# Eight-core causal attention: x normalised in four lots, sums over V turned in blocks by VectorE, a new order of the maxima, and another split of the row copies

## The chip, the cores and the metric

The kernel runs on the 8 cores of one Trainium2 chip, in two dies (cores 0 to 3 and 4 to 7). The cores exchange nothing. A time is the device time of the slowest core in microseconds (us). TensorE is called PE, VectorE DVE, ScalarE ACT and GpSimd POOL; SP issues DMAs.

## The reference

One layer over x of 2 batches, 1024 tokens and 128 features, with 16 heads of 8 features:

```
xn  = layernorm(x)
Q, K, V = heads(xn @ WQ), heads(xn @ WK), heads(xn @ WV)
score = Q K^T / sqrt(8) + causal mask
score = exp(score - max(score, axis=-1))
out = (score / sum(score)) @ V, heads side by side, @ WO
ffn = bf16(dequant(fp8(bf16(xn) / s_in) @ fp8(kernel / s_k))) + bias
result = x + out + ffn
```

## The kernel before, in words

**Work of a core.** Each core takes 256 queries of one batch (every fourth token) against all 1024 keys. `QT`=2 tiles of 128 are queries, `KT`=8 tiles are keys; tiles 0 and 1 of `xs` are the queries, 2 to 9 the keys. The 16 heads are taken in `NG`=4 groups of `J`=4.

**Head.** x comes in three chunks (`xq`, `xk[0]`, `xk[1]`). DVE takes mean and variance (`bn_stats`, `bn_aggr`), ACT the root (`take_std`), DVE the reciprocal (`take_rstd`) and the normalised tiles `xn`, with POOL taking one key tile. This goes in two lots, tiles 0 to 5 and 6 to 9. PE turns the tiles (`turn_x`, a product with `eye`), ACT copies them out (`take_xnT`), PE multiplies by WQ or WK (`project`), ACT copies to `qk` (`take_qk`; DVE copies the second half of the first key chunk). `q_first` holds the queries of group 0, masked by head.

**Rows.** Groups 1 to 3 use bf16 operands: `qk` is cut into three bf16 parts (`cut_part`, `take_rest`, `take_low`), and DMAs from SP and ACT spread them over rows of `qt` (queries) and `kr` (keys; six term rows for each half of the keys) in `spread_queries` and `spread_keys`. PE may not begin group 1 before the six term rows of the first half of the keys and all query rows are there (`wait_rows`).

**The plan.** PE's steady work is a string of letters, `ORDER`, one letter for an operation; the other engines take their parts in the same order.

- A (`max_scores`): scores of a strip of queries in a PSUM bank of a ring of three; DVE reduces them to maxima (`take_max`). Ten A's make a group. Group 0 runs in fp32 from `qk`, the others in bf16 from `kr`.
- T (`turn_max`): the group's maxima and its query rows are brought to one bank by small products; ACT (groups 0 to 2) or DVE (group 3) copies it to `qz`.
- S (`scores`): scores for the softmax, five steps for a group; ACT takes the exponential to `probs`.
- V (`values`): `probs` times V and a column of ones, summed in `ps_out`; after the fifth step ACT copies it to `raw`.
- O (`turn out`): PE turns `raw` by 128x128 products with `eye`; DVE divides by the sums into `att`.
- D: the fp8 product, whose operands POOL has made by then. x, p, v: turn, projection and V products of the head.

**Tail.** After the last V, ACT copies `raw`, PE turns it, DVE divides, PE turns `att` (all 128 features), ACT copies `attT`, PE multiplies by WO, DVE adds x and the fp8 result, SP stores.

Of the kernel before, what the change touches and what calls it, by code (L numbers as in the profile page):

```python
# [28 lines left out]
H = 16  # L29
# [8 lines left out]
J = 4  # L38
# [44 lines left out]
WARM = 14  # L83


COLS = SQ + S
CHUNKS = [(0, QT), (QT, KT // 2), (QT + KT // 2, KT // 2)]
LOTS = [range(0, QT + KT // 2), range(QT + KT // 2, NT)]

POOL_TILES = [QT + 3]  # L90
CUTS = [slice(128 * first, 128 * (first + tiles)) for first, tiles in CHUNKS]


CONSTS = {}
_at = 0
for _name, _width in (("eye", 128), ("heads", J // 2)):
    CONSTS[_name] = slice(_at, _at + _width)
    _at += _width
NCONST = _at

# [35 lines left out]
def plan():  # L136

    names = {"T": "turn", "S": "scores", "V": "values", "O": "turn out", "D": "dense", "x": "turn x", "p": "project", "v": "project v"}
# [9 lines left out]
UNITS = [op for op in PLAN if op[0] in ("A", "turn", "turn out", "dense")]  # L148
# [5 lines left out]
def layer_kernel(nc, xk, xq, w_in, wf, s_in, s_k, bias, consts_in, bits_in, out):  # L154
    ctx = ExitStack()
    with ctx:
# [7 lines left out]
        consts = sb("consts", [128, NCONST], fp32)  # L164
        bits = sb("bits", [128, 3 * 64], u32)
# [9 lines left out]
        w_sb = sb("w_sb", [128, 4, D], fp32)  # L175
# [14 lines left out]
        raw = sb("raw", [128, NG, SQ], fp32)  # L190
        sums_inverse = sb("sums_inverse", [128, NG, QT, J], fp32)
        att = sb("att", [128, QT, H, DK], fp32)
# [25 lines left out]
        TURN_BANKS = [0, 1, 2]  # L218
        Q_BANK, K_BANKS, K_HALF_BANK, V_BANKS = 3, [0, 1], 6, [7, 3]
        ps_y, ps_attT = ps[:, 0:QT, 0:D], ps[:, QT:2 * QT, 0:128]  # L220

        x_loaded = [sem(f"x_loaded{n}") for n in range(len(CHUNKS))]
        consts_loaded = sem("consts_loaded")
        w_loaded = [sem(f"w_loaded{n}") for n in range(2)]
# [19 lines left out]
        half_projected = sem("half_projected")  # L244
# [3 lines left out]
        qk_half_ready = sem("qk_half_ready")  # L248
# [14 lines left out]
        out_free = sem("out_free")  # L263
        out_turned = sem("out_turned")
        sums_ready = sem("sums_ready")
        att_ready = sem("att_ready")
        att_turned = sem("att_turned")
# [12 lines left out]
        def const(name):  # L280
            return consts[:, CONSTS[name]]

        def proj(n):
            return ps[:, ([Q_BANK] + K_BANKS)[n], 0:CHUNKS[n][1] * 128]

        strip_eye, mask, ident = (bits[:, 64 * n:64 * (n + 1)].bitcast(bf16) for n in range(3))
        vr_heads = vr[:, :, 0:H * VC].rearrange("p t (h e) -> p t h e", h=H)
# [4 lines left out]
        def load_x(eng, n, src):  # L292
            first, tiles = CHUNKS[n]
            eng.dma_start(xs[:, first:first + tiles, :], src).then_inc(x_loaded[n], 16)
# [50 lines left out]
        def _(pool):  # L345


            pool.memset(kr[:].rearrange("p n a t -> p (n a t)").bitcast(fp32), BF16_ONES).then_inc(rows_set, 1)  # L348
# [3 lines left out]
            pool.wait_ge(rstd_ready, 1)  # L352
# [43 lines left out]
            take_rest(0)  # L396
            take_rest(1)
            take_low(0)
# [16 lines left out]
        def _(act):  # L415
            load_x(act, 1, xk[0])
            for n in range(2):
# [530 lines left out]
```

## Time and profile before

| What | Value |
|---|---|
| median of 3 runs (60.79 to 61.29) | 60.92 us |
| profiled execution, device time | 61.01 us |
| its span on the slowest core (core 2); the 8 cores | 59.5 us; 58.6 to 59.5 us |
| busy in that span: PE, DVE, ACT, POOL | 86%, 65%, 55%, 48% |

The span runs from the first to the last instruction of a core, so 1.5 us of the device time lie outside it. The profiled execution is 0.09 us above the median. A PE that is busy is not PE at its peak, since the ends of products are modelled.

### The profile page before, as it was taken

To read this page: it belongs to the slowest core of one execution; us is meant where nothing else is said; L and a number is where in the kernel's file an instruction comes from. 1 tells how busy PE (TensorE), PEld (TensorE's weight loads), DVE (VectorE), ACT (ScalarE), POOL (GpSimd) and SP (SyncE) were. 2 spreads that over 40 slices of the span, in tenths; PEclk is the share of its full clock that TensorE was granted. 3 is DMA by queue.
4 is the path that set the end of the run, shared out by engine and by line. 5 is a ranking of instruction groups with operands and counts; after the bars stand their busy time and mean duration, and the time that the engine had idled before them with its cause. 6 is when DMAs were issued, how large, how long until landed. Compare 5 with 4: busy or idle time off the path is not lost.

```text
span 59.5 us, 2454 instructions; the slowest of 8 cores (58.6 to 59.5 us)
## 1 busy us (share of the span) xinstructions
PE 51.1 (86%) x896; PEld 26.1 (44%) x896; DVE 38.4 (65%) x119; ACT 32.6 (55%) x50; POOL 28.6 (48%) x43
## 2 busy tenths in 40 slices
PE   0999888599998998989999899999979999993720
PEld 0333155232133766736455463465436555551410
DVE  1609595858929668799999499993955712612230
ACT  0090228646170943559944589486969469962300
POOL 4999130465707487778786888887000040000000
PEclk9999999999999999999999999999999999999985
DMA  0298632047572997000000000000000000000003
GB/s 0 52 288 101 213 63 52 4 98 185 140 203 61 248 256 154 0 11 0 0 11 0 6 0 11 0 0 11 0 0 11 0 0 6 11 0 0 0 0 88
DMA packets 4459, 3.40 MB, mean 57 GB/s; under 512 B 992, under 2 KB 4192, under 8 KB 4448
## 3 DMA queue, kind: packets, MB, share of 16 engines
q1 hardware_dynamic: 3008, 1.97, 13.5%
q10 hardware_dynamic: 1440, 1.28, 9.8%
q8 instruction: 7, 0.11, 0.9%
q14 instruction: 4, 0.03, 0.3%
HBM read 1.15 MB, written 0.13 MB: 22 GB/s over the span
## 4 chain that ended last, share of the span: by engine, by line
PE 53%; SPq 13%; DMA 11%; DVE 6%; issue 6%; ACT 5%; DVEq 0%; ACTq 0%
PE ps L838 17%; PE ps L817 11%; PE ps L751 10%; SPq L305 6%; SPq L299 6%; DMA kr<-parts 6%; DMA xs<-xq 5%; PE ps L759 2%; DVE stats L528 2%; DVE xn L290 2%; PE ps L697 2%; PE ps L771 2%; PE ps L795 2%; PE ps L826 2%; PE ps L881 1%
## 5 line engine op out<-in xcount | busy, mean ns | idle before, releaser
L584 DVE TENSOR_REDUCE half_max<-ps 128x1 f32<-128x512 f32 (+1 forms) x32 | 19.7, 651 | 4.8 <-PE ps L759 3.2
L496 ACT ACTIVATE probs<-ps 128x1024 f32<-128x1024 f32 (+1 forms) x20 | 18.2, 938 | 5.9 <-PE ps L826 5.8
L838 PE MATMUL ps<-probs,vr 128*32 128x256 f32 (+7 forms) x256 | 11.4, 293 | 0.1
L751 PE MATMUL ps<-kr,qt 64*32 64x512 bf16 (+3 forms) x144 | 8.0, 330 | 0.4 <-DMA kr<-parts 0.4
L751 PE MATMUL ps<-qk,q_first 64*32 64x512 f32 (+3 forms) x96 | 7.5, 490 | 0.9 <-DVE qk L563 0.7
L817 PE MATMUL ps<-qz,kr 64*128 64x256 bf16 (+7 forms) x128 | 7.4, 225 | 0.5 <-ACT qz L507 0.5
L666 PE MATMUL ps<-idle 128*128 128x512 bf16 x14 | 5.6, 581 | 1.6 <-DVE idle L517 1.6
L759 PE MATMUL ps<-bits 64*32 64x128 bf16 (+1 forms) x96 | 5.8, 234 | 0.3 <-issue 0.3
L838 PEld LDWEIGHTS ps<-probs,vr 128*32 128x32 f32 x256 | 4.8, 109 | 2.8 <-issue 1.4
L389 POOL TENSOR_TENSOR rest<-qk,parts 128x512 f32<-128x512 f32 (+1 forms) x3 | 3.0, 999 | 5.4 <-ACT parts L451 5.4
L817 PEld LDWEIGHTS ps<-qz,kr 64*128 64x128 bf16 x128 | 3.2, 94 | 5.2 <-issue 5.0
L580 DVE TENSOR_REDUCE half_max<-ps 128x2 f32<-128x256 f32 (+1 forms) x8 | 4.4, 555 | 1.2 <-PE ps L759 1.0
L751 PEld LDWEIGHTS ps<-kr,qt 64*32 64x32 bf16 x144 | 2.9, 89 | 3.9 <-issue 2.2
L826 PE MATMUL ps<-bits 64*128 64x128 bf16 (+1 forms) x40 | 4.2, 205 | 0.0
L751 PEld LDWEIGHTS ps<-qk,q_first 64*32 64x32 f32 x96 | 2.2, 105 | 4.2 <-issue 4.0
L666 PEld LDWEIGHTS ps<-idle 128*128 128x128 bf16 x14 | 1.9, 138 | 4.8 <-issue 4.8
L393 POOL TENSOR_TENSOR parts<-rest,parts 128x512 bf16<-128x512 f32 (+1 forms) x3 | 3.0, 994 | 1.9 <-ACT parts L451 1.9
L348 POOL MEMSET kr<- 128x4096 f32 x1 | 3.5, 3511 | 0.4 <-POOLq L885 0.4
L411 POOL TENSOR_TENSOR dense_bias<-dense,bias_sb 128x256 bf16<-128x256 bf16 x1 | 0.7, 667 | 5.9 <-DVE dense L635 5.9
L433 ACT ACTIVATE xnT<-ps 128x512 f32<-128x512 f32 (+1 forms) x3 | 1.6, 526 | 3.5 <-PE ps L676 3.5
L528 DVE BATCH_NORM_STATS2 stats<-xs 128x6 f32<-128x128 f32 x10 | 2.1, 276 | 1.8 <-DMA xs<-xq 1.8
L759 PEld LDWEIGHTS ps<-bits 64*32 64x32 bf16 x96 | 2.6, 92 | 1.3 <-issue 1.2
(89 smaller groups left out, 72.0 us busy)
## 6 DMA issues: line engine op xcount, KB each, us to landing
kr<-parts SPq DMA_DIRECT2D x8, 128.0 KB, 3.3
kr<-parts ACTq DMA_DIRECT2D x4, 128.0 KB, 3.3
xs<-xk ACTq DMA_DIRECT2D x1, 256.0 KB, 3.4
w_sb<-w_in ACTq DMA_DIRECT2D x2, 128.0 KB, 6.0
xs<-xk SPq DMA_DIRECT2D x1, 256.0 KB, 6.1
qt<-parts SPq DMA_DIRECT2D x4, 64.0 KB, 2.0
xs<-xq SPq DMA_DIRECT2D x1, 128.0 KB, 3.2
qt<-parts ACTq DMA_DIRECT2D x2, 64.0 KB, 3.1
```

The costliest lines, as they stand in the source:

```text
L299: eng.dma_start(qt[i:128:8, :, :].rearrange("p a t -> p (a t)"), parts[:, p, 0:SQ]).then_inc(q_loaded, 16)
L305: eng.dma_start(kr[i:128:8, n, :, :].rearrange("p a t -> p (a t)"), parts[:, p, CUTS[n + 1]]).then_inc(k_loaded[n], 16)
L348: pool.memset(kr[:].rearrange("p n a t -> p (n a t)").bitcast(fp32), BF16_ONES).then_inc(rows_set, 1)
L496: act.activation(probs[:, n % P_RING, :].rearrange("p (n c) -> p n c", n=J)[:, :, 0:used], ps_scores[:, n % S_RING, :, :].rearrange("p b ( ...
L580: return dve.tensor_reduce(flat[:, ends[0]:ends[1] + 1:ends[1] - ends[0]], bank[:, 0:2 * 128 * pieces[0][3]].rearrange("p (u k) -> p u k", ...
L584: last = dve.tensor_reduce(flat[:, at:at + 1], bank[:, col:col + 128 * tiles], AX.X, ALU.max, negate=True)
L666: pe.matmul(ps[:, 7, :], idle[:, 0:128], idle[:], start=True, stop=True)
L751: last = pe.matmul(bank[STRIP * n:STRIP * (n + 1), col:col + tiles * 128], queries, keys, start=(m == 0), stop=not masked and m == len(pie ...
L759: last = pe.matmul(diagonals if apart > 128 else diagonals.rearrange("p (u c) -> p u c", u=count), strip_eye[rows, 0:STRIP], mask[rows, :] ...
L817: pe.matmul(banks[:, h, at:at + width(t)], tile_keys(2 * g + a, t)[rows], qz[rows, 2 * g + a, STRIP * t:SQ], start=(at == 0), stop=False, ...
L826: last = pe.matmul(diagonals, mask[rows, :], strip_eye[rows, 0:2 * pieces * STRIP].rearrange("p (a u c) -> p a u c", a=2, u=pieces), start ...
L838: last = pe.matmul(ps_out[32 * j:32 * j + 32, STRIP * t:SQ], vr[:, t, VC * (J * g + j):VC * (J * g + j) + VW], probs[:, n % P_RING, at:at ...
```

## The change

- x is loaded and normalised in four lots (2 query tiles, 2, 2 and 4 key tiles); each lot has its own statistics, root, reciprocal, turn, and projection. `eye` is made by POOL rather than loaded; `bits` moves to SP's queue and holds the head masks; the weights come one matrix a DMA, WO last, from SP. POOL's tile is now the second key tile. Three 256-column products of zeros follow the projections, and the block of such products at the start has 13 in place of 14.
- ACT issues the two middle terms of the first half of the keys, right after it has cut them, instead of SP; some rows of the second half go from ACT to SP.
- O is gone. DVE turns 32x32 blocks (`turn_out`), takes reciprocals, divides, and after the last group turns `divided` back (`turn_back`); the letters F place these steps. WO's rows are put in the order that this gives. One product per query tile ends it (the new O). For the last group DVE reads the sums out of PSUM.
- For group 3 PE no longer adds the query rows in T; DVE adds them (`add_queries`) as it copies.
- The string is new: A's stand ahead of S's and V's by one or two places.

```
 ORDER = (
-    "AAxAApAAAAAAvAAAvTAASAASAASAASVAAVVAASVTVAASAASAASVAAVSAAVST"
-    "VVAASASAASVSVTSDVSVOVSSVOOSVSVVVO"
+    "AAxAApAAAAAAvAAAvTAAASAASAAVSAAVVAAVTASAASVAASAASVAASVASTV"
+    "FAASASAAVVFSSVTSDVSVSVVFSFFSVFFFVSVFVVO"
 )
-WARM = 14
+WARM = 13
+LOTS = [(0, QT), (QT, 2), (QT + 2, 2), (QT + KT // 2, KT // 2)]
-POOL_TILES = [QT + 3]
+POOL_TILES = [QT + 1]
...
             load_x(sp, 0, xq)
-            sp.dma_start(consts[:], consts_in).then_inc(consts_loaded, 16)
-            load_x(sp, 2, xk[1])
+            load_x(sp, 2, xk[0][:, 2:4, :])
+            load_x(sp, 3, xk[1])
+            sp.dma_start(bits[:], bits_in).then_inc(bits_loaded, 16)
...
             spread_keys(sp, 0, 0)
-            spread_keys(sp, 1, 0)
             spread_queries(sp, 2)
             spread_keys(sp, 2, 0)
-            spread_keys(sp, 0, 1, [2])
+            spread_keys(sp, 0, 1, [1, 2])
+            spread_keys(sp, 1, 1, [4])
             spread_keys(sp, 2, 1)
+            sp.dma_start(wo_sb[:], wo_in).then_inc(wo_loaded, 16)
...
+            pool.memset(eye[:], 1.0).then_inc(eye_set, 1)
+            pool.wait_ge(eye_set, 1)
+            pool.affine_select(out=eye[:], in_=eye[:], pattern=[[-1, 128]], compare_op=ALU.is_equal, fill=0.0, base=0,
+                               channel_multiplier=1).then_inc(eye_set, 1)
...
             take_rest(0)
+            take_low(0)
+            pool.wait_ge(xn_ready, NT - len(POOL_TILES))
             take_rest(1)
-            take_low(0)
...
             take_std(0)
+            take_std(1)
+            take_std(2)
             take_xnT(0)
             take_xnT(1)
             take_qk(0)
-            take_std(1)
+            take_xnT(2)
+            take_qk(1)
+            take_std(3)
+            take_qk(2)
             cut_part(0, 0)
-            take_qk(1)
             cut_part(0, 1)
             cut_part(1, 0)
             act.wait_ge(qt_zero, 1)
             spread_queries(act, 1)
-            take_xnT(2)
+            take_xnT(3)
             cut_part(1, 1)
-            take_qk(2)
+            spread_keys(act, 1, 0)
+            take_qk(3)
...
+            def turn_out(g, tile=None):
+                at = part_of(tile)
+                if tile is None:
+                    dve.wait_ge(out_free, g + 1)
+                    source = raw[:, g, :]
+                else:
+                    dve.wait_ge(probs_free, NSTEP * NG)
+                    source = ps_out[:, 32 * at.start:32 * at.stop]
+                dve.transpose(by_query[:, g, at, :].rearrange("p s c -> p (s c)"), source).then_inc(out_turned, 1)
...
+            def turn_back(tile):
+                at = part_of(tile)
+                dve.wait_ge(att_ready, NG + tile)
+                dve.transpose(attT[:, 32 * at.start:32 * at.stop], divided[:, at, :, :].rearrange("p s g d -> p (s g d)")
+                              ).then_inc(attT_ready, 1)
...
+            for take_part in (turn_out, invert_sums, divide):
+                for t in range(QT):
+                    take_part(NG - 1, t)
             for t in range(QT):
...
+                turn_back(t)
...
-                for h in range(2):
+                for h in range(2) if g in TURN_ON_ACT else ():
                     half = slice(HALF * h, HALF * (h + 1))
                     pe.matmul(ps_a[half, u % A_RING, :], ident[:, half],
...
+            def output():
+                wait_bank(len(UNITS))
+                wait_bank(len(UNITS) + 1)
+                pe.wait_ge(wo_loaded, 16)
                 for t in range(QT):
...
+                    pe.wait_ge(attT_ready, t + 1)
+                    pe.matmul(ps_y[t], attT[:, t * 128:(t + 1) * 128], wo_sb[:], start=True, stop=True).then_inc(y_ready, 1)
```

What the change moves, at three places. First PE from the block of zero products to the first A's; `xn` are the tiles to be turned, `w_sb` rows are projections, `q_first` rows are A's of group 0. Before:

```order
L666 MATMUL ps<-idle 128x512 x14
L676 MATMUL ps<-consts,xn 128x128 x6
L690 MATMUL ps<-xnT,w_sb 128x256
L686 MATMUL ps<-xnT,w_sb 128x256
L687 MATMUL ps<-xnT,w_sb 128x256
L751 MATMUL ps<-qk,q_first 32x512 x8
```

The change:

```order
L693 MATMUL ps<-idle 128x512 x13
L703 MATMUL ps<-eye,xn 128x128 x4
L710 MATMUL ps<-xnT,w_sb 128x256
L703 MATMUL ps<-eye,xn 128x128 x2
L710 MATMUL ps<-xnT,w_sb 128x256 x2
L689 MATMUL ps<-idle 128x256 x3
L773 MATMUL ps<-qk,q_first 32x512 x8
```

The queries' projection now stands after four turned tiles instead of six, and the last two key tiles of the first half are turned behind it.

Next PE around the last group's T, where `max_parts` rows are T, `qz` rows S and `probs` rows V, and `raw` rows (before alone) are O. Before, the T and, further on, the first O's:

```order
L771 MATMUL ps<-qt,bits 64x512 x2
L779 MATMUL ps<-bits,max_parts 64x64 x16
...
L838 MATMUL ps<-probs,vr 32x96 x4
L838 MATMUL ps<-probs,vr 32x160 x4
L795 MATMUL ps<-consts,raw 128x128 x2
L838 MATMUL ps<-probs,vr 32x128 x4
...
L838 MATMUL ps<-probs,vr 32x256 x4
L795 MATMUL ps<-consts,raw 128x128 x4
```

The change, at the same T and from the step that ends group 2:

```order
L801 MATMUL ps<-bits,max_parts 64x64 x16
...
L854 MATMUL ps<-probs,vr 32x96 x4
L854 MATMUL ps<-probs,vr 32x160 x4
L854 MATMUL ps<-probs,vr 32x128 x4
L833 MATMUL ps<-qz,kr 128x64 x4
```

The two 512-column products of T and the six 128x128 products of O are no longer there.

Last DVE, from the reductions of group 3 to the final sums. Before, the end of its queue:

```order
L648 TENSOR_TENSOR x_dense<-xs,dense_bias 128x256
L652 RECIPROCAL sums_inverse<-ps 128x4
L654 TENSOR_TENSOR att<-ps,sums_inverse 128x32
L652 RECIPROCAL sums_inverse<-ps 128x4
L654 TENSOR_TENSOR att<-ps,sums_inverse 128x32
L659 TENSOR_TENSOR y<-ps,x_dense 128x128 x2
```

The change, one block turn among the reductions and then the end:

```order
L577 TENSOR_REDUCE half_max<-ps 128x1 x2
L612 STREAM_TRANSPOSE by_query<-raw 128x256
L577 TENSOR_REDUCE half_max<-ps 128x1 x3
...
L612 STREAM_TRANSPOSE by_query<-ps 128x128 x2
L617 RECIPROCAL sums_inverse<-by_query 128x4 x2
L622 TENSOR_TENSOR divided<-by_query,sums_inverse 128x4x8 x2
L629 STREAM_TRANSPOSE attT<-divided 128x128 x2
L682 TENSOR_TENSOR y<-ps,x_dense 128x128 x2
```

DVE has taken over what PE and ACT did between the last V and WO's product, and one of its new turns stands inside the reductions of group 3.

## Rows read from the trace of the kernel before

**Rows 1.** Busy us by stage (PE, PEld, DVE, ACT, POOL), granted clock, DMA share, core 2.

```profile
11.66:22.55 10.89, 10.26 (x134) 4.52 (x135) 7.57 (x21) 5.62 (x10) 6.30 (x7) 1.00 0.67 167
34.00:44.00 10.00, 9.69 (x254) 5.23 (x254) 8.34 (x20) 7.52 (x9) 6.42 (x9) 1.00 0.02 3
```

**Rows 2.** Timeline of the head, core 2 (start, length, engine, line, operation, idle before).

```profile
4.38 1.26 DVE L528 BATCH_NORM_STATS2 stats<-xs 128x6 f32<-128x128 f32 x6 [1.76 <-DMA xs<-xq]
5.74 0.51 DVE L534 BATCH_NORM_AGGREGATE moments<-stats 128x2 f32<-128x6 f32 x6
6.75 0.19 DVE L540 RECIPROCAL rstd<-std 128x6 f32<-128x6 f32 x1 [0.49 <-ACT std L428]
7.05 1.42 DVE L290 TENSOR_SCALAR xn<-xs,moments,rstd 128x128 f32<-128x128 f32 x5
7.14 0.84 POOL L290 TENSOR_SCALAR xn<-xs,moments,rstd 128x128 f32<-128x128 f32 x1 [1.22 <-DVE rstd L540]
8.97 0.67 PE L690 MATMUL ps<-xnT,w_sb 128*128 128x256 f32 x2
9.74 0.39 ACT L441 ACTIVATE qk<-ps 128x256 f32<-128x256 f32 x1
11.09 0.42 DVE L563 COPY qk<-ps 128x256 f32<-128x256 f32 x1 [0.15 <-PE ps L687]
11.66 1.41 PE L751 MATMUL ps<-qk,q_first 64*32 64x512 f32 x16 [0.68 <-DVE qk L563]
```

**Rows 3.** Timeline of SP's DMA issues and of PE's first bf16 A's, core 2.

```profile
10.71 1.90 SPq L299 DMA_DIRECT2D qt<-parts  x3
16.90 1.78 SPq L299 DMA_DIRECT2D qt<-parts  x1
18.77 3.09 SPq L305 DMA_DIRECT2D kr<-parts  x3
22.55 0.74 PE L751 MATMUL ps<-kr,qt 64*32 64x512 bf16 x12 [0.37 <-DMA kr<-parts]
```

**Rows 4.** Busy time by stage again, core 2, one microsecond of the spreading.

```profile
18.00:19.00 1.00, 0.74 (x16) 0.22 (x11) 1.00 (x3) 0.00 (x0) 0.92 (x1) 1.00 0.13 31
```

**Rows 5.** Timeline of PE, core 0, where the same A's begin without a wait.

```profile
22.32 0.61 PE L751 MATMUL ps<-kr,qt 64*32 64x512 bf16 x12
```

**Rows 6.** Chain that ended last, core 2: S, V, T of group 3, O's (start, length).

```profile
28.87 0.33 PE ps L817 x8
31.83 0.57 PE ps L838 x16
45.62 0.34 PE ps L771 x2
48.28 0.37 PE ps L795 x2
50.41 0.59 PE ps L795 x4
```

**Rows 7.** Timeline of DVE, core 2, the first reductions of the last group.

```profile
41.30 1.62 DVE L584 TENSOR_REDUCE half_max<-ps 128x1 f32<-128x384 f32 x3 [0.97 <-PE ps L759]
```

**Rows 8.** Chain that ended last, core 2, the tail after the last V.

```profile
53.73 0.29 ACT raw L489
54.56 0.20 DVE sums_inverse L652
56.01 0.86 PE ps L881 x4
56.96 0.29 DVE y L659
```

**Rows 9.** Busy time by stage, core 3, the products with WO (columns as rows 1).

```profile
55.00:57.00 2.00, 1.20 (x4) 0.93 (x4) 0.58 (x2) 0.28 (x1) 0.00 (x0) 0.53 0.00 0
```

**Rows 10.** Timeline of PE, core 7: the first turned tiles.

```profile
7.70 1.50 PE L676 MATMUL ps<-consts,xn 128*128 128x128 f32 x6 [1.62 <-DVE xn L290]
```

**Rows 11.** Busy time by stage, core 7, the head from there.

```profile
7.50:11.66 4.16, 3.14 (x12) 1.80 (x12) 3.40 (x18) 2.25 (x6) 1.32 (x2) 1.00 0.11 27
```

More of the change, by code:

```diff
@@ L292, in load_x @@
         def load_x(eng, n, src):
-            first, tiles = CHUNKS[n]
+            first, tiles = LOTS[n]
             eng.dma_start(xs[:, first:first + tiles, :], src).then_inc(x_loaded[n], 16)
@@ L425, in take_std @@
             def take_std(n):
-                tiles = slice(LOTS[n].start, LOTS[n].stop)
+                tiles = slice(LOTS[n][0], sum(LOTS[n]))
                 act.wait_ge(var_ready, n + 1)
@@ L520, in _, with take_stats @@
             dve.memset(qt[:].rearrange("p a t -> p (a t)").bitcast(u32), 0).then_inc(qt_zero, 1)
-            def take_stats(tiles):
-                for t in tiles:
-                    for c, (first, _) in enumerate(CHUNKS):
-                        if t == first:
-                            dve.wait_ge(x_loaded[c], 16)
+            def take_stats(n):
+                dve.wait_ge(x_loaded[n], 16)
+                for t in range(LOTS[n][0], sum(LOTS[n])):
                     last = dve.bn_stats(stats[:, t, :], xs[:, t, :])
-                return last
+                last.then_inc(stats_ready, 1)
             def take_moments(n):
                 dve.wait_ge(stats_ready, n + 1)
-                for t in LOTS[n]:
+                for t in range(LOTS[n][0], sum(LOTS[n])):
                     last = dve.bn_aggr(moments[:, t, :], stats[:, t, :])
@@ L609, in _ @@
+            steps_left = []
+            for unit in PLAN:
+                if unit[0] == "finish":
+                    g, third = divmod(unit[1], 3)
+                    (turn_out, invert_sums, divide)[third](g)
+                if unit not in UNIT_AT:
+                    continue
+                u, g = UNIT_AT[unit], unit[1]
                 bank = ps_a[:, u % A_RING, :]
@@ L614, in _ @@
                 if unit[0] == "turn" and g in TURN_ON_ACT:
-                    continue
-                if unit == ("turn out", NG - 1):
                     continue
@@ L658, in _, with keep_warm @@
                 dve.wait_ge(y_ready, t + 1)
-                dve.tensor_tensor(y[:, t, :], ps_y[:, t, :], x_dense[:, t, :], ALU.add).then_inc(y_done, 1)
+                dve.tensor_tensor(y[:, t, :], ps_y[t], x_dense[:, t, :], ALU.add).then_inc(y_done, 1)
         @block.tensor
         def _(pe):
+            def keep_warm(count):
+                for _ in range(count):
+                    pe.matmul(ps[:, A_BANK + A_RING - 1, 0:C // 2], idle[:, 0:128], idle[:, 0:C // 2], start=True, stop=True)
             pe.wait_ge(idle_set, 1)
@@ L668, in turn_x @@
             def turn_x(n):
-                first, tiles = CHUNKS[n]
+                first, tiles = LOTS[n]
                 for i in range(tiles):
@@ L891, in build_program @@
     return nc
-def core_constants(share):
-    import numpy as np
-    c = np.zeros((128, NCONST), np.float32)
-    p = np.arange(128)
-    c[:, CONSTS["eye"]] = np.eye(128)
-    c[:, CONSTS["heads"]] = p[:, None] % PAIRS == np.arange(J // 2)
-    return c
 def core_bits(share):
```

224 lines of the change are left out of this document (94 added, 130 removed).

## The prediction

> **What bounds the kernel now.** I read the stages first, then the timeline of each stage's start and end, then the chain. By stage, PE works for 10.26 us of the 10.89 from the first A to the first bf16 A, and for 9.69 us of ten in the middle, at a granted clock of 1.00 throughout [rows 1]. DVE is the next: 8.34 us of the same ten. So from 11.66 us, where the first A starts [rows 2], to 53.65, just ahead of the copy after the last V [rows 8], the length of PE's queue sets the time, with about 0.3 us of idle time in ten. What can be won lies in four places: an earlier first A, fewer products on PE, PE's few waits, and the tail of 3.6 us between 53.65 and the end of the last addition at 56.96 + 0.29 = 57.25 [rows 8], in which four engines hand one small piece to each other.
>
> **The change part by part.** The sum is made on the profiled execution (61.01, 0.09 above the median), and each gain is then taken off the median of 60.92, since it shifts both alike.
>
> *Head.* Before, six tiles are measured together: statistics for 1.26 us (0.21 each), a gap of 0.10, moments for 0.51 [rows 2], so the last moment stands at 6.25. In three pairs the same work has two more such gaps: 6.45. But ACT takes the roots of the first two pairs meanwhile, so the reciprocal follows at once, and the first normalised tile 0.30 after it (6.75 to 7.05 in rows 2): about 6.77 in place of 7.05. Tiles follow at 1.42 / 5 = 0.28, with one more reciprocal and its gaps (0.3) before the last pair, which ends near 8.4. So the queries are turned 0.28 earlier, about 7.3 to 7.8, and their copy ends near 8.2. Their projection now stands behind four turned tiles instead of six: it starts near 8.37 instead of 8.97, lasts 0.67, and ACT copies it at 9.14 instead of 9.74. PE turns the last pair meanwhile; ACT copies that at 9.42, right behind (two such copies start 0.28 apart), until 9.8. PE projects the pair at 9.95, for 0.67 with its drain; ACT, which has taken the fourth root by then, copies it from 10.67 to 11.05. The first A follows 0.15 later, as it does the DVE copy in rows 2 (11.09 + 0.42 to 11.66): 11.2 against 11.66, a gain of **0.45**. Two queues are moved past. POOL now makes `eye` first: a memset and a select of 128 columns. No row shows the select; POOL's slowest of that width is its normalised tile, 0.84, so the two take between 0.2 and 1.7, and I take 0.8, hidden by the 1.22 in which POOL waited for its tile [rows 2]; at the upper end up to 0.2 is lost. `bits` goes behind the key tiles on SP, and DVE waits for it ahead of `q_first`; a landing up to about 10.4, 0.8 ahead of the first A, costs nothing by my estimate. I take 0.1 to 0.6. The products of zeros lie in PE's wait before the first A (0.68) and cost nothing there.
>
> *Rows of the keys.* SP starts spreading at 10.71 [rows 3], when ACT has cut the queries. In the new order ACT cuts them only after the third projection's copy, near 11.0 to 11.4, so SP starts 0.7 later. Against it two of its nine issues ahead of the last needed one are gone (2 x 0.6, from 1.90 / 3). Net the last row is sent 0.5 earlier, and the first bf16 A is wanted 0.45 earlier. On core 2 PE waited 0.37 for it [rows 3]; on core 0, as on four others of the eight, it did not wait [rows 5]. ACT now issues two DMAs (1.2) ahead of its copy of the second half of the keys; that copy then ends near 17.2 as before, when PE could use it 0.3 sooner, but the A behind it waits for DVE's bank anyway. I take **0.2**, between 0 and 0.37. Weighed against a rule: in the microsecond from 18 to 19, when SP was still at the single issue that took 1.78, the DMA engines were busy for a share of 0.13 only [rows 1, 3, 4], so here issuing, not moving, sets the landing. The Trainium skill, DMA: Bandwidth & Descriptors, section Issuing engines are not separate DMA queues, says that DMAs from several engines run on the same 16 DMA engines, so that splitting them over issuers saves only the time to issue. By that rule read strictly the gain here is nothing, and the sum is 58.1; the row speaks for the gain.
>
> *O and the last T.* The chain holds O's products with 0.37 and 0.59, and T's two wide ones with 0.34 [rows 6]. All stand in PE's queue where PE is the bound: **0.96** and **0.3** (0.8 to 1.0; 0.2 to 0.34, since DVE's copy becomes an addition of the same 512 columns).
>
> *What DVE gets for it.* One block turn and one reciprocal fall among the reductions of group 3. No row shows a block turn; DVE's nearest are a copy of 256 columns out of PSUM, 0.42 [rows 2], and an addition of 128, 0.29 [rows 8]. I take these, one element a cycle; if 4-byte blocks ran at half that rate, 0.7 and 0.45. The covering idle time is the 0.97 before the first reduction of group 3 [rows 7], of which the V that moved ahead of it takes about 0.36: 0.6 is left for 0.42. The other turns come when DVE has no reductions left.
>
> *The order of A's.* The products are the same; only waits change. Going through PE's queue with the durations of the rows (three A's 0.74 without their masks in rows 3, S 0.33 and V 0.57 in rows 6), I find no place in which a bank of the ring or an exponential is late by more than 0.1, and the tightest is group 3's T, whose maxima are ready 0.25 ahead of it. PE's 0.31 idle in the ten middle microseconds [rows 1] may go or double: **0.2**, between -0.4 and 0.4.
>
> *Tail.* Before: 3.6. Now: 0.08 to start; block turns for two query tiles (0.3, the second 0.22 behind); two reciprocals (0.18, from 0.20 in rows 8) and two products of the same size, one tile's step filling the other's wait, with 0.09 for a semaphore where none fills it (56.87 to 56.96 in rows 8); block turns back. The first tile's is done 0.08 + 0.3 + (wait 0.14) + 0.18 + 0.09 + 0.19 + 0.09 + 0.28 = 1.35 after the last V, the second's at 1.55. PE takes 0.15 to start (as in the head), the second product ends 0.5 later (an estimate from the 0.86 of both in rows 8), then 0.09 and 0.29 for the addition: 1.55 + 0.15 + 0.5 + 0.09 + 0.29 = 2.6. Gain 1.0; I take **0.9**, between 0.4 (turns at half rate, four of them partly in a row) and 1.1.
>
> Sum: 0.45 + 0.2 + 0.96 + 0.3 + 0.2 + 0.9 = 3.0, so 60.92 - 3.0 = **57.9**. With all low ends 60.92 - 1.1 = 59.8, with all high ends 60.92 - 3.8 = 57.1.
>
> **The rivals.**
>
> *DVE becomes the bound of group 3.* It is busy 8.34 of ten, and A's stand closer together. If the block turn and the reciprocal (0.6) find no idle time, T of group 3 comes 0.6 later, and everything after it: 57.9 + 0.6 = 58.5. For it: only 0.25 of slack by my count. Against it: the 0.97 in rows 7.
>
> *The head's gain is given back to the rows.* SP's spreading starts 0.7 later; if one more issue takes 1.78 like the one in rows 3, the last row lands 0.7 later than wanted, and PE waits for it on all cores: the first two terms are gone, 58.5 to 58.7. For it: issue times here differ by a factor of three. Against: five of eight cores had no wait.
>
> *The turns aren't cheap.* Block turns at half rate or slower leave the tail 3.2 long, 0.4 saved: 58.4 to 58.6.
>
> *The clock falls in the head (the one that ends slower).* PE has gaps before the first turned tile and between the lots. If the granted clock falls to the lower level of 1.2 GHz there, each microsecond of work that the rows show at 2.4 takes one more; with the gain of 3.0, the change is slower than before once more than 3.0 us of the 10.26 of the first stage [rows 1] run at that level: four would give 61.9. For it: core 3 shows what a fall costs, 1.20 for the products that take 0.86 on core 2, in two microseconds at a mean of 0.53 [rows 8, 9]. Against it: core 7 stood idle for 1.62 ahead of its first turned tile and kept 1.00 afterwards [rows 10, 11], longer than any gap that I expect. The Trainium skill, TensorE: Matmul & The Clock Gate, section Part 1: The HAM clock gate (the "warmup" mystery), has the slow level as the default, which activity releases; by that rule the fall is possible, and no row of the head shows it.
>
> **How the numbers follow.** The forecast (57.1 to 58.3) gets 0.52, DVE as bound 0.12, rows late 0.13, dear turns 0.10, two or more of these at once (59 to 60.9) 0.08, the clock 0.05. About 1% (0.6 us) is what a measurement of this kernel can tell from no change. Only the clock, or mishaps that add up beyond the low end of 59.8, leave that: faster by over 1% (under 60.3) 0.90, within 1% 0.06 (most of the last case and a little of the clock's), slower 0.04. The range 57.0 to 59.6 leaves out the clock, the worst of the pairs and a gain beyond the high ends.
>
> **What would show it.** The first A near 11.2 on a core whose query tiles land at 4.3; no wait, or under 0.2, before the first bf16 A; PE without O's and a stretch from the first A to the last V of 40.3 to 40.8 instead of 42; DVE's block turns at 0.3 and 0.4; from the last V to the last addition 2.6 to 2.8. The prediction is wrong if a block turn takes over 0.6, if PE's row before the first bf16 A or before the last T has a wait of over 0.5, or if the granted clock is under 1.00 before the last V.

## The result and the profile after

| Kernel | median, us | ratio to before, 95% interval |
|---|---|---|
| before | 61.11 (60.79 to 61.31, 4 runs) | 1 |
| changed | 59.05 (58.86 to 59.33, 4 runs) | 0.967 [0.962, 0.972] |

Single executions are now and then disturbed (some core is longer at a lower granted clock): the ratios leave these out and the medians do not, so that in the table of the experiments the medians of copy_first, low_behind and three_lots stand high, with undisturbed executions of 59.25 to 59.70, of 58.80 and 59.23, and of 59.45 and 59.79.

The change saves 2.06 us where 3.0 were forecast. Its profiled execution took 59.33 us of device time, with a span of 57.8 on the slowest core (core 6). I read core 2 as before, on which x lands almost alike (first statistics at 4.44 and 4.38). The stages, as the mean of the eight cores of each profile, are read from the starts and ends of the rows that the prediction used (T from the start of its first `max_parts` product, behind the two wide ones):

| Stage | before | after | difference |
|---|---|---|---|
| first statistics to first A | 7.31 | 7.00 | -0.31 |
| first A to first bf16 A | 10.63 | 10.91 | +0.28 |
| first bf16 A to T of group 0 | 1.99 | 2.12 | +0.13 |
| T of group 0 to T of group 3 | 20.89 | 20.36 | -0.53 |
| T of group 3 to the end of the last V | 7.83 | 7.51 | -0.32 |
| last V to the end of the last addition | 3.76 | 2.69 | -1.07 |
| sum | 52.41 | 50.59 | -1.82 |

The first statistics began 0.23 earlier on average (4.40 to 4.17), which makes up the rest; but that mean goes from 4.02 to 4.59 in the profiles of the variants below, so it isn't shown to come from the change. So 41.3 us of steady work in the middle became 40.9, though about 1.2 us of products had left PE. On core 0, where PE waited for no key row [rows 5], it went from 40.96 only to 40.91.

The same two stages of core 2 as in [rows 1] (busy PE, PEld, DVE, ACT, POOL, granted clock, DMA share):

```profile
11.42:22.43 11.01, 9.59 (x136) 4.49 (x136) 8.45 (x18) 5.56 (x10) 6.09 (x7) 1.00 0.57 150
34.00:44.00 10.00, 9.97 (x268) 5.57 (x264) 9.07 (x24) 7.97 (x12) 7.21 (x10) 1.00 0.01 3
```

PE is idle for 1.42 us of the first stage (0.63 before), and for 0.03 in the ten middle microseconds, where DVE has gone from 8.34 to 9.07. (The two middle windows do not hold the same work, as the changed kernel is ahead by then.) The clock kept 1.00. The head, against [rows 2]:

```profile
4.44 0.49 DVE L518 BATCH_NORM_STATS2 stats<-xs 128x6 f32<-128x128 f32 x2 [1.83 <-DMA xs<-xq]
6.88 0.86 DVE L286 TENSOR_SCALAR xn<-xs,moments,rstd 128x128 f32<-128x128 f32 x3
7.38 1.07 PE L703 MATMUL ps<-eye,xn 128*128 128x128 f32 x4 [1.37 <-DVE xn L286]
8.56 0.67 PE L710 MATMUL ps<-xnT,w_sb 128*128 128x256 f32 x2
10.12 0.67 PE L710 MATMUL ps<-xnT,w_sb 128*128 128x256 f32 x2 [0.25 <-ACT xnT L435]
11.42 1.29 PE L773 MATMUL ps<-qk,q_first 64*32 64x512 f32 x16 [0.30 <-ACT qk L439]
```

Each step is there, from the projection on 0.1 to 0.2 later than forecast. Then ACT's own queue and PE, to the first bf16 A (against [rows 3]; ACTq rows are ACT issuing DMAs):

```profile
12.99 1.49 ACTq L295 DMA_DIRECT2D qt<-parts  x2
14.58 0.60 ACT L435 ACTIVATE xnT<-ps 128x512 f32<-128x512 f32 x1 [1.67 <-issue]
15.33 1.10 PE L710 MATMUL ps<-xnT,w_sb 128*128 128x512 f32 x2 [0.57 <-ACT xnT L435]
15.78 1.33 ACTq L301 DMA_DIRECT2D kr<-parts  x2
17.21 0.60 ACT L439 ACTIVATE qk<-ps 128x512 f32<-128x512 f32 x1 [1.51 <-PE ps L710]
17.95 1.22 PE L773 MATMUL ps<-qk,q_first 64*32 64x512 f32 x12 [0.48 <-ACT qk L439]
22.43 0.61 PE L773 MATMUL ps<-kr,qt 64*32 64x512 bf16 x12
```

PE waits twice, 0.57 and 0.48, for a copy by ACT, and both times ACT is issuing DMAs first (the turned tiles were there at 13.3). The first pair of issues stood at the same place before, and PE did not wait for the copies:

```profile
12.63 1.24 ACTq L299 DMA_DIRECT2D qt<-parts  x2
13.96 0.60 ACT L433 ACTIVATE xnT<-ps 128x512 f32<-128x512 f32 x1 [1.42 <-PE ps L676]
16.62 0.60 ACT L441 ACTIVATE qk<-ps 128x512 f32<-128x512 f32 x1 [1.55 <-PE ps L690]
```

Now the two copies come 0.62 and 0.59 later (14.58 and 17.21), while the first A comes 0.24 earlier. The wait for a key row at 22.43 is gone. Group 3's maxima on DVE and the T behind them, on PE (against [rows 7]):

```profile
39.67 0.43 DVE L612 STREAM_TRANSPOSE by_query<-raw 128x256 f32<-128x256 f32 x1
40.70 1.62 DVE L577 TENSOR_REDUCE half_max<-ps 128x1 f32<-128x384 f32 x3 [0.59 <-PE ps L781]
43.23 0.19 DVE L617 RECIPROCAL sums_inverse<-by_query 128x8 f32<-128x8 f32 x1
43.87 0.17 DVE L591 TENSOR_TENSOR max_rest<-neg_max,max_parts 128x8 f32<-128x8 f32 x1
44.27 0.20 DVE L592 TENSOR_TENSOR max_parts<-neg_max,max_parts 128x8 bf16<-128x8 f32 x1 [0.23 <-issue]
44.58 0.20 DVE L596 TENSOR_TENSOR max_parts<-max_rest,max_parts 128x8 bf16<-128x8 f32 x1
44.92 0.44 PE L801 MATMUL ps<-bits,max_parts 128*64 128x64 bf16 x16 [0.21 <-DVE max_parts L596]
```

PE waits 0.21 for the maxima, and on DVE there is a gap of 0.23 between two subtractions, in which DVE waits for nothing that the profile shows. The tail, against [rows 8]:

```profile
52.46 0.51 DVE L612 STREAM_TRANSPOSE by_query<-ps 128x128 f32<-128x128 f32 x2 [1.60 <-PE ps L854]
52.90 0.36 DVE L617 RECIPROCAL sums_inverse<-by_query 128x4 f32<-128x4 f32 x2
53.18 0.38 DVE L622 TENSOR_TENSOR divided<-by_query,sums_inverse 128x32 f32<-128x32 f32 x2
53.48 0.51 DVE L629 STREAM_TRANSPOSE attT<-divided 128x128 f32<-128x128 f32 x2
53.93 0.68 PE L812 MATMUL ps<-wo_sb,attT 128*128 128x128 f32 x4 [1.60 <-DVE attT L629]
54.50 0.52 DVE L682 TENSOR_TENSOR y<-ps,x_dense 128x128 f32<-128x128 f32 x2 [0.52 <-PE ps L812]
```

From 52.34, the end of the last V, to 55.02 it takes 2.68 instead of 3.63.

### The profile page after: what moved, and what is told of

Read it like the earlier page. It is cut to its first block, busy times and chain, and to the rows that moved or that the text cites. A ratio compares the mean times of both kernels' runs of the same rounds, so it can differ in the third digit from the quotient of the medians.

```text
span 57.8 us, 2442 instructions; the slowest of 8 cores (56.3 to 57.8 us)
## 1 busy us (share of the span) xinstructions
PE 47.8 (83%) x886; PEld 24.9 (43%) x886; DVE 41.0 (71%) x124; ACT 32.4 (56%) x50; POOL 29.2 (51%) x45
## 4 chain that ended last, share of the span: by engine, by line
PE 53%; DVE 12%; issue 10%; ACT 7%; DMA 6%; ACTq 5%; POOL 1%; DVEq 0%; POOLq 0%
PE ps L854 16%; PE ps L773 13%; PE ps L833 8%; DMA xs<-xq 6%; PE ps L717 4%; ACT parts L447 3%; DVE half_max L577 3%; ACTq L295 3%; PE ps L710 2%; ACTq L301 2%; DVE stats L518 2%; PE ps L801 2%; PE ps L793 2%; PE ps L703 2%; ACT probs L492 2%
## 5 line engine op out<-in xcount | busy, mean ns | idle before, releaser
L854 PE MATMUL ps<-probs,vr 128*32 128x224 f32 (+7 forms) x256 | 11.4, 292 | 0.2
L773 PE MATMUL ps<-qk,q_first 64*32 64x512 f32 (+3 forms) x96 | 6.7, 490 | 1.2 <-ACT qk L439 0.8
L693 PE MATMUL ps<-idle 128*128 128x512 bf16 x13 | 4.8, 551 | 1.6 <-DVE idle L509 1.6
L710 PE MATMUL ps<-xnT,w_sb 128*128 128x256 f32 (+1 forms) x8 | 3.0, 461 | 0.9 <-ACT xnT L435 0.8
L286 DVE TENSOR_SCALAR xn<-xs,moments,rstd 128x128 f32<-128x128 f32 x9 | 3.0, 394 | 0.5 <-DVE rstd L530 0.3
L435 ACT ACTIVATE xnT<-ps 128x256 f32<-128x256 f32 (+1 forms) x4 | 1.7, 436 | 2.7 <-issue 1.7
```

What stands on the lines that cost most here:

```text
L693: pe.matmul(ps[:, 7, :], idle[:, 0:128], idle[:], start=True, stop=True)
L710: pe.matmul(proj(n), w_sb[:, min(n, 1), :], xnT[:, lot(n)], start=True, stop=True).then_inc(projected, 1)
L773: last = pe.matmul(bank[STRIP * n:STRIP * (n + 1), col:col + tiles * 128], queries, keys, start=(m == 0), stop=not masked and m == len(pie ...
L854: last = pe.matmul(ps_out[32 * j:32 * j + 32, STRIP * t:SQ], vr[:, t, VC * (J * g + j):VC * (J * g + j) + VW], probs[:, n % P_RING, at:at ...
```

## The experiments

Theory: the products left PE and the tail got shorter, as forecast, but two other things took back about a microsecond: ACT's DMA issues in front of copies that PE needs, and DVE's gap ahead of the last T. A third, DVE's small subtractions beside POOL, showed itself only when the first was taken away; in the changed kernel each takes under 0.3. The rivals are that DVE's reductions bound these stages, that rows of keys do, or that the block turn and the reciprocal among the reductions do. Stages below are medians of the eight cores; the changed kernel has 10.93 from the first A to the first bf16 A, 2.11 from there to T of group 0, 5.66 from T of group 2 to T of group 3, and 7.43 (on three cores 7.69) from there to the end of the last V.

| Kernel | median, us | ratio to before | stages |
|---|---|---|---|
| copy_first | 59.59 | 0.979 [0.973, 0.986] | 10.41, 2.89, 5.73, 7.42 |
| both_first | 58.99 | 0.971 [0.969, 0.974] | 10.25, 2.61, 5.72, 7.42 |
| low_behind | 59.54 | none | 9.95, 1.96, 5.97, 7.42 |
| rows_as_before | 59.46 | 0.973 [0.965, 0.981] | 10.98, 1.98, 5.66, 7.34 |
| turn_later | 59.04 | 0.972 [0.966, 0.979] | 10.93, 2.12, 5.38, 7.71 |
| pad_nine | 58.92 | 0.969 [0.965, 0.974] | 10.91, 2.11, 5.72, 7.42 |
| later_fewer | 58.90 | 0.966 [0.960, 0.972] | 10.91, 2.12, 5.38, 7.38 |
| three_lots | 60.22 | 0.978 [0.972, 0.985] | 10.99, 2.10, 5.38, 7.71 |
| old_order | 59.75 | 0.978 [0.976, 0.981] | 10.93, 2.13, 5.55, 7.63 |
| wide_back | 58.91 | 0.969 [0.964, 0.975] | 10.89, 2.13, 5.66, 7.62 |
| best | 58.10 | 0.953 [0.948, 0.959] | 10.24, 1.91, 5.38, 7.35 |
| after_again | 59.00 | 0.969 [0.965, 0.974] | 10.90, 2.11, 5.68, 7.41 |

Each ratio is to the kernel before as it ran beside it on the same chip; for low_behind there is none. Many intervals are half a per cent wide to each side (0.3 us), so the smaller questions are settled by the stages, not by the times.

**copy_first.**

```
-            spread_keys(act, 1, 0)
             take_qk(3)
+            spread_keys(act, 1, 0)
```

> The changed kernel with one pair exchanged on ACT: the copy of the second half of the keys (take_qk(3)) now stands ahead of ACT's two DMA issues of key rows. Theory 1 (these issues, 1.34 us on core 0, hold the copy and PE's second half of group 0): PE's wait of 0.42 to 0.49 on ACT before the A's of the second half goes, and the stage from the first A to the first bf16 A falls from 10.9 us (median of cores) to 10.4 to 10.6; time 0.3 to 0.5 us under the changed kernel. Theory 2 (DVE's reductions set the pace of the end of group 0; PE waits 0.3 to 0.4 for them right behind): the stage stays at 10.8 or more, the wait only moves to DVE, time within 0.15 us. Theory 3 (the rows sent by ACT are now the last to land): a wait on a DMA shows before the first bf16 A and the stage stays at 10.9 or grows.

Theory 1 holds for its stage: 10.93 became 10.41 and PE's wait for ACT's second copy is gone. The time did not follow (0.979 against 0.967), since 0.78 was lost right behind, which no theory had expected. Core 2, POOL's last cut and DVE's maxima of group 0:

```profile
21.95 1.16 POOL L395 TENSOR_TENSOR parts<-rest,parts 128x512 bf16<-128x512 f32 x1 [1.20 <-ACT parts L447]
22.11 1.02 DVE L591 TENSOR_TENSOR max_rest<-neg_max,max_parts 128x8 f32<-128x8 f32 x1
24.45 0.41 PE L793 MATMUL ps<-qt,bits 128*64 128x512 bf16 x2 [0.97 <-DVE half_max L577]
```

A subtraction of 8 columns that takes 0.17 in the changed kernel takes 1.02 here, and ends with POOL's. PE then waits 0.97 for the reductions behind it. POOL's cut begins 10.65 after the first A here and 9.60 in the changed kernel (21.95 and 11.30; 21.02 and 11.42), and ACT's two issues ahead of ACT's own cut took 2.25 instead of 1.33.

**both_first.**

```
             cut_part(1, 0)
+            take_xnT(3)
             act.wait_ge(qt_zero, 1)
             spread_queries(act, 1)
-            take_xnT(3)
             cut_part(1, 1)
-            spread_keys(act, 1, 0)
             take_qk(3)
+            spread_keys(act, 1, 0)
```

> As the run before, and ACT's copy of the last four turned key tiles (take_xnT(3)) also stands ahead of ACT's two issues of query rows. Theory 1 (ACT's issue time in front of copies that PE waits for is what the first stage lost): the wait of 0.42 to 0.57 before the fourth projection goes too, and the stage from the first A to the first bf16 A falls to 10.0 to 10.2 us, 0.7 to 0.9 under the changed kernel. Theory 2 (DVE is next): no more than 0.2 beyond the run before, the rest turns up as waits on half_max. Theory 3 (the rows get late): a wait on a DMA before the first bf16 A, or before T of group 0.

Both waits for ACT go. The stage falls to 10.25, with a wait for a key row of 0.25 to 0.44 on six cores; the next stage stays long, at 2.60 to 2.67 on five cores, again by one slow subtraction (1.03 on core 5). Between theories 1 and 3, and no gain in time (0.971).

**low_behind.** both_first, and on POOL:

```
             take_rest(2)
+            pool.wait_ge(max_ready, 1)
             take_low(2)
```

> The kernel of both_first, and POOL begins its last cut of the keys (take_low(2)) only when DVE has finished the maxima of group 0. Theory 1 (in both_first the gain of the first stage, 0.7 us, was lost again because DVE's subtractions of 8 columns took 1.0 instead of 0.2 us while POOL's subtraction of 512 columns ran): every such row of DVE is at 0.17 to 0.28, from the first bf16 A to T of group 0 it is 1.9 to 2.0 us instead of 2.6, the stage from the first A to the first bf16 A stays at 10.0 to 10.4, and the time is 0.5 to 0.8 us under the changed kernel. Theory 2 (PE's wait there is for DVE's order or for ACT's copies of V, not for POOL): 2.6 stays. Theory 3 (the second half of the keys is now late): a wait on a DMA before the seventh A or the second S of group 1.

Theories 1 and 3 both came true, at two places. With POOL kept out, the same subtraction is short again and the stage to T is 1.96 instead of 2.61; but the second half of the keys now comes too late. Core 2:

```profile
21.45 0.17 DVE L592 TENSOR_TENSOR max_rest<-neg_max,max_parts 128x8 f32<-128x8 f32 x1
26.02 0.40 PE L774 MATMUL ps<-kr,qt 64*32 64x512 bf16 x4 [0.59 <-DMA kr<-parts]
```

From T of group 0 to T of group 1 it takes 8.73 instead of 7.85, which gives the gain back, so that the time of theory 1 did not come.

**rows_as_before.** On SP behind the rows of part 0, and on ACT ahead of `take_qk(3)` (the second half's rows are shared out as before, too):

```
             spread_keys(sp, 0, 0)
+            spread_keys(sp, 1, 0)
...
             cut_part(1, 1)
-            spread_keys(act, 1, 0)
             take_qk(3)
```

> The changed kernel with the key rows sent as before: ACT's two issues in the first stage are back on SP and ACT's in the second half of the keys are two and two again. Theory 1 (ACT's issues hold the copy of the second half of the keys): PE's wait of 0.42 to 0.49 on ACT there goes, but SP sends the last row of the first half of the keys 1.0 to 1.4 us later, so a wait on a DMA of 0.2 to 0.8 shows before the first bf16 A: the stage 10.6 to 11.2 instead of 10.9, time within 0.3. Theory 2 (no row is late since these DMAs land 2 us ahead): 10.4 and no wait on a DMA, time 0.4 lower. Theory 3 (DVE's maxima of group 0 meet POOL again, as in copy_first): from the first bf16 A to T 2.6 to 2.9 instead of 2.1.

Theory 1: PE no longer waits for ACT's second copy, but on every core for a row of the keys, and the stage is the same. On core 2:

```profile
21.76 0.72 PE L772 MATMUL ps<-kr,qt 64*32 64x512 bf16 x12 [0.34 <-DMA kr<-parts]
```

So sending by ACT did remove the wait for the row, and cost as much in ACT's queue.

**turn_later.**

```
-"FAASASAAVVFSSVTSDVSVSVVFSFFSVFFFVSVFVVO"
+"AASASAAVVSSVTSDFFVSVSVVFSFFSVFFFVSVFVVO"
```

> The changed kernel with the block turn and the reciprocal of group 0's sums moved behind T of group 3 in the order, so that none of these steps stands among DVE's reductions of group 3. Theory 1 (DVE bounds group 3's T, by these steps and by a gap of 0.23 between two of its instructions, which lies in front of the 104th instruction of DVE and now falls behind the maxima): from T of group 2 to T of group 3 5.3 to 5.4 us instead of 5.66, no wait of PE before T; time 0.25 to 0.35 us under the changed kernel. Theory 2 (only the reciprocal, 0.26 with its gaps, was in the way and the 0.23 gap belongs to the maxima's own chain): 5.45 to 5.55, and the gap is still at the second subtraction. Theory 3 (the steps pile up behind T and delay DVE's addition or the tail): T earlier but the stage from T to the last V longer by as much.

5.38 as theory 1 has it, but 0.28 is lost behind T, on all cores. DVE's addition of the query rows, which starts 0.2 after T's products in the changed kernel, starts 0.55 after them (44.40 + 0.44 = 44.84 to 45.39), and S has to wait (0.38 for the addition on six cores, 0.23 for ACT on core 2). Core 2:

```profile
44.40 0.44 PE L801 MATMUL ps<-bits,max_parts 128*64 128x64 bf16 x16
45.39 0.69 DVE L635 TENSOR_TENSOR qz<-ps,qt 128x512 bf16<-128x512 f32 x1 [1.18 <-PE ps L801]
```

**pad_nine.**

```
             dve.memset(qt[:]...).then_inc(qt_zero, 1)
+            for n in range(9):
+                dve.memset(pad[:, n:n + 1], 0.0)
```

> The changed kernel with nine tiny memsets of DVE more, in its idle time before x lands; nothing else differs, so DVE does more work. Theory 1 (the 0.23 gap in the chain of group 3's maxima belongs to a place in DVE's stream of instructions, counted from its start): the gap moves nine instructions ahead, to the first reduction of group 3, where DVE waits for PE anyway (0.60); from T of group 2 to T of group 3 it is 5.4 to 5.5 us instead of 5.66, and the time is 0.15 to 0.25 us lower. Theory 2 (the gap belongs to these instructions or to the semaphore between them): it stays at the second subtraction of group 3, 5.66 as before, time within 0.1.

The gap left the subtractions, as theory 1 has it, but went five operations ahead, not nine, to the last reduction, where it costs the same (5.72): DVE's semaphore waits count too, and four of them lie between. The forecast of a gain was wrong, the gap's tie to the stream right:

```profile
42.38 0.69 DVE L576 TENSOR_REDUCE half_max<-ps 128x2 f32<-128x512 f32 x1 [0.34 <-issue]
43.71 0.19 DVE L595 TENSOR_TENSOR max_parts<-neg_max,max_parts 128x8 bf16<-128x8 f32 x1
```

**later_fewer.** turn_later, and the memsets of `eps` and `half_max` are POOL's.

> The kernel of turn_later, and two memsets of DVE at the start are made by POOL, so that DVE has two instructions less ahead of all the others. Theory 1 (the lasting gap of about 0.3 us, which in turn_later fell before DVE's addition of the query rows of group 3 and cost there what was won before T, moves on by as many instructions, behind that addition): from T of group 2 to T of group 3 5.38 as in turn_later, and from there to the end of the last V 7.43 instead of 7.71; time 0.25 us under the changed kernel. Theory 2 (the 7.71 belongs to the order of the steps behind T, not to a gap): 7.71 stays and the time is that of turn_later.

Theory 1: 5.38 stays and the loss behind T is gone; the addition follows T's products (44.52 + 0.44) after 0.18:

```profile
44.52 0.44 PE L801 MATMUL ps<-bits,max_parts 128*64 128x64 bf16 x16
45.14 0.69 DVE L635 TENSOR_TENSOR qz<-ps,qt 128x512 bf16<-128x512 f32 x1 [0.81 <-PE ps L801]
```

From T of group 0 to the end of the last V that makes 0.26 less than in the changed kernel (mean of the cores), too little for the time to show.

**three_lots.**

```
-LOTS = [(0, QT), (QT, 2), (QT + 2, 2), (QT + KT // 2, KT // 2)]
+LOTS = [(0, QT), (QT, 4), (QT + KT // 2, KT // 2)]
```

> The changed kernel with three lots instead of four: the query tiles, then the four key tiles of the first half together (measured, normalised, turned, projected as one), then the last four. Theory 1 (the head's gain comes from passing the first keys on in pairs): from the first statistics to the first A 7.2 to 7.5 us instead of 6.98, against 7.28 before; time 0.2 to 0.5 us above the changed kernel unless a later wait swallows it. Theory 2 (it comes from measuring the two query tiles apart from the keys): 6.9 to 7.05, no difference in time. Theory 3 (a later first A costs nothing, since ACT's issues delay the second half of the keys by a fixed amount counted from the landing of x): 7.2 to 7.5, but from the first A to the first bf16 A 0.2 to 0.4 less than 10.9, and no difference in time.

Theory 1: 7.27, against 6.98, on the six cores whose granted clock was 1.00 in that stage (cores 1 and 5 had 0.79 and took 8.05 and 8.33). And something that I had not asked for: this kernel keeps the block turn and the reciprocal among group 3's reductions, but has one operation of DVE and four of its semaphore waits less ahead of T, and its T comes at 5.38 too, with no wait of PE. The gap has gone to the addition (46.45 instead of about 46.1), and 7.71 follows as in turn_later:

```profile
45.46 0.44 PE L791 MATMUL ps<-bits,max_parts 128*64 128x64 bf16 x16
46.45 0.69 DVE L627 TENSOR_TENSOR qz<-ps,qt 128x512 bf16<-128x512 f32 x1 [1.17 <-PE ps L855]
```

So the gap, not the block turn or the reciprocal, made T late in the changed kernel.

**old_order.** The string of before, each O of groups 0 to 2 as FFF.

> The changed kernel with the string of before, in which each O of groups 0 to 2 has become the three steps F. Theory 1 (the new order cost time in group 3, since it puts DVE's steps and its 0.23 gap into the chain to T of group 3): from T of group 0 to the end of the last V 27.4 to 27.5 us instead of 27.8 (28.58 of before less 0.96 for O and 0.24 for the two wide products), time 0.3 us lower. Theory 2 (the new order gives the 0.2 us of the prediction): 28.0, time 0.2 us higher. Theory 3 (a gap of DVE falls into the chain here too): T of group 3 has a wait of 0.2 or more, 27.7 to 27.9, no difference in time.

None of the three: from T of group 0 to the end of the last V 28.40 (mean; 28.71 before, 27.87 in the changed kernel). With the old order, 1.2 us less of products gave 0.31. Core 2 shows who takes the place:

```profile
45.21 0.44 PE L801 MATMUL ps<-bits,max_parts 128*64 128x64 bf16 x16
46.20 0.69 DVE L635 TENSOR_TENSOR qz<-ps,qt 128x512 bf16<-128x512 f32 x1 [1.14 <-PE ps L865]
47.15 0.40 PE L833 MATMUL ps<-qz,kr 64*128 64x256 bf16 x4 [0.46 <-DVE qz L635]
50.10 0.40 PE L833 MATMUL ps<-qz,kr 64*128 64x96 bf16 x8 [0.18 <-ACT probs L492]
```

The wait of 0.46 is DVE's gap again, as in turn_later: the addition starts 0.55 after T's products. So the 0.31 is less than the products alone would have given; how much less no run shows. The new order is worth 0.53 in the stages, and about 0.6 in the time. That isn't the gap: 0.51 of it lies between T of group 0 and T of group 2 (15.21 to 14.70), ahead of the gap in both kernels.

**wide_back.**

```
-                for h in range(2) if g in TURN_ON_ACT else ():
+                for h in range(2):
```

(and DVE copies instead of adding.)

> The changed kernel in which PE adds the query rows of group 3 again by two 512-column products ahead of T, and DVE only copies. Theory 1 (PE waits for DVE's maxima there anyway, so the two products cost nothing): from T of group 2 to T of group 3 5.64 to 5.70 as in the changed kernel, the wait before T gone, time within 0.05. Theory 2 (the prediction's 0.3: PE is the bound): 5.9 and 0.24 to 0.3 us more.

Theory 1: the two products fill the time in which PE waited for the maxima, and T starts when it did (the stage behind it: 7.53 against 7.51, mean of the cores; the 7.62 in the table comes from a row of V products that is long on five cores here and on three in the changed kernel, see the end of the next section).

```profile
44.05 0.41 PE L793 MATMUL ps<-qt,bits 128*64 128x512 bf16 x2
44.33 0.44 PE L801 MATMUL ps<-bits,max_parts 128*64 128x64 bf16 x16
```

**best.** both_first and later_fewer, with ACT's `cut_part(0, 2)` ahead of its key rows as well, so that POOL's last cut comes earlier.

> later_fewer and both_first together, with ACT's first cut of the second half of the keys also ahead of its two key rows' issues, so that POOL is through with its last cut before DVE's maxima of group 0. Theory 1 (the three causes are separate: ACT's issues in front of copies 0.7 to 0.9 us, DVE's chain to T of group 3 with its gap 0.28, DVE's small subtractions beside POOL): the stage from the first A to the first bf16 A 10.0 to 10.3, from there to T of group 0 1.9 to 2.3, T of group 2 to T of group 3 5.38, from there to the end of the last V 7.4; time 0.8 to 1.1 us under the changed kernel. Theory 2 (the rows of the keys set the first bf16 A once the copies are in time): a wait on a DMA of 0.3 or more there on most cores and the stage at 10.5, time 0.5 lower. Theory 3 (what is won ahead is given back at the next wait, on the second half of the keys or on ACT): the sum of the stages from the first A to T of group 1 falls by less than 0.3.

**after_again.**

> The changed kernel itself, on the same chip as best, to set the two side by side. All theories: its stages as in its first profile (10.9, 2.1, 7.85, 6.85, 5.66, 7.4 to 7.7, 2.69) and a ratio of 0.962 to 0.972.

On one chip, best has 58.10 and the changed kernel 59.00. The two first stages give 0.7 and 0.2, T of group 3 the 0.3, and 0.1 is lost again between T of group 0 and T of group 1; theory 1, with something of theory 2: on five cores PE now waits 0.28 to 0.34 for a row of the keys, and on all eight 0.31 to 0.38 for DVE's reductions before that. Core 2:

```profile
17.60 0.91 PE L773 MATMUL ps<-qk,q_first 64*32 64x384 f32 x18 [0.38 <-DVE half_max L577]
21.19 0.65 PE L773 MATMUL ps<-kr,qt 64*32 64x512 bf16 x12 [0.34 <-DMA kr<-parts]
43.31 0.44 PE L801 MATMUL ps<-bits,max_parts 128*64 128x64 bf16 x16
```

## Why the prediction was right in sign and its gain 1 us too large

The 59.05 lies in the range (57.0 to 59.6), but beyond the forecast's own case (57.1 to 58.3), where I had put two rivals at once. That the range holds it is in part luck: its slow side was made for rivals that did not come as I had told them, and it covered losses with other causes. None of my signs of being wrong shows in the profile (no wait before the first bf16 A, 0.21 before the last T); PE's waits of 0.57 and 0.48 stood at places that I had not named. By its steps:

- **What bounds.** "The length of PE's queue sets the time" held for the middle as long as PE had that much to do. With 1.2 us taken from it, PE waited for DVE and ACT (old_order), for DVE in part because of the gap. I had also taken core 2, the slowest, as typical: of its 41.96 us from the first A to the end of the last V, 0.4 lay in its wait for a row and 0.5 between T of group 2 and T of group 3 (6.14, where five cores have 5.56 to 5.65); the mean is 41.33.
- **Head, 0.45.** Mis-sized: 0.30. three_lots shows that the pairs give it.
- **Rows of the keys, 0.2.** This step failed. The wait went, as forecast. But ACT's copy, which I had let end near 17.2 as before (16.62 + 0.60), began at 17.21 and ended at 17.81, and "the A behind it waits for DVE's bank anyway" was wrong: PE waited 0.48 for the copy, after 0.57 for the copy before, for which I had no term. The stage grew by 0.28 on average, so nearly all that the head had won was spent here (copy_first, both_first). The rival that gives the head's gain back came true at its place, by ACT's issues instead of SP's.
- **O products, 0.96; last T's products, 0.3; order, 0.2.** These steps failed too. The products went, but most of their time stayed: together the terms should have given 1.46; from T of group 0 to the end of the last V it was 0.84, and 0.13 was lost ahead of it. All six O products stood behind T of group 3, and that stage got shorter by 0.32 only. The two wide products gave nothing, as PE waited for the maxima there (wide_back); all products at the old order gave 0.31, and the order 0.53 instead of 0.2 (old_order). My count of queues had the maxima of group 3 ready 0.25 ahead of T, and PE waited 0.21 for them; the count had no way to see the gap of 0.23, which stood harmless in a division by the sums before.
- **DVE as bound of group 3.** PE did wait (0.21), but the cause that I priced at 0.6, block turn and reciprocal, is refuted by three_lots.
- **Tail, 0.9.** 0.95 on core 2, 1.07 on average, as the cores with a lower clock there [rows 9] had 0.3 more to lose. A block turn of 256 columns took 0.43 and two of 128 took 0.51; no turn was dear.
- **Clock.** 1.00 from the first statistics to the last V on all cores of the changed kernel's first profile. But the rival is real: in the profile of after_again, core 1 had a mean of 0.79 from the first statistics to the first A and took 8.03 for it where the others took 6.98. From 10 to 12 us it was at 0.50, the lower level:

```profile
10.00:12.00 2.00, 2.00 (x7) 1.24 (x6) 0.83 (x6) 1.34 (x4) 0.00 (x0) 0.50 0.00 0
```

PE had stood idle there for 1.21 ahead of its first turned tile; core 2 of the first profile stood idle for 1.37 and kept 1.00. Whether the change makes such a fall more frequent, no run shows.

Left open: what holds PE in the last stage, which takes 7.33 on one core, 7.42 on four and 7.69 on three. Nearly all of the difference is in one row, 24 products of V, which takes 0.86, 0.98 or 1.25. Cores 0 and 1:

```profile
47.68 0.98 PE L854 MATMUL ps<-probs,vr 128*32 128x96 f32 x24
46.83 1.25 PE L854 MATMUL ps<-probs,vr 128*32 128x96 f32 x24
```

On core 1 two products of the row start 0.26 apart where on core 0 they start 0.10 apart; no run shows why.

## What to carry to other kernels

ACT could not copy while it issued DMAs (1.33 us for two in the changed kernel): count each issue in the queue of the copies behind it, as one counts an operation. Before booking a product that leaves the bound engine, look for who is next at the same spot; the gain may need a new order to be had (0.31 with the old one, 0.53 more with the new). Read a stage on all cores before taking the slowest as the rule.

## What the runs showed of the hardware

**DVE beside POOL.** DVE's subtraction of 8 columns took 1.02 instead of 0.17 while POOL subtracted 512 (copy_first), and 0.17 with POOL held back (low_behind). The Trainium skill, SBUF — State Buffer, section Who interferes with whom, says that a DVE instruction with two inputs in SBUF contends with a POOL instruction that reads SBUF, and that the second to issue blocks; the trace agrees (1.02 us, ending with POOL's 1.16, which began 0.16 earlier). On every core of copy_first one such subtraction takes 1.0 to 1.2. In the changed kernel itself an operation of two columns (`half_inverse`) takes 0.99 to 1.15 beside POOL's cut on every core, at a place where DVE has time to spare.

**A gap that keeps its place in DVE's stream.** Number all of DVE's instructions in the trace, its semaphore waits among them: in each of the thirteen kernels and on every core the 188th begins 0.40 to 0.44 after the one before it, whatever it is. (Without the waits it is the changed kernel's 104th, as the expectation of turn_later counts.) In the changed kernel it is a subtraction that begins 0.08 after the one before it in groups 1 and 2. Between two operations it shows as idle time; the kernel before has it in a division:

```profile
49.47 0.19 DVE L643 TENSOR_TENSOR att<-ps,sums_inverse 128x32 f32<-128x32 f32 x1 [0.21 <-issue]
```

In three_lots the 188th is the addition, in turn_later and old_order the semaphore wait ahead of it, in pad_nine the last reduction. In later_fewer and best it is a wait that passes while the addition still runs, and costs nothing. That it is an instruction fetch is a guess. The Trainium skill, Runtime: NRT & Kernel Launch, section Instruction fetch mechanics, says that crossing from one block of instructions to the next is mostly hidden; no run here shows what the gap is, and here a gap was not hidden when it stood on the path.

**DMA issues.** Two issues of key rows by ACT took 1.2 to 1.3 us in the changed kernel, and 2.0 to 2.7 on the cores of copy_first, where they stand behind the copy; no run shows why.
